# A DLRM tower with a CIN layer: moves by way of DRAM, a sixth picked field, the last layer on VectorE

## The chip, the cores and the metric

One NeuronCore of one Trainium2 chip runs the kernel. The metric is the device time of one execution in microseconds (us): 266.23 us is the median of three runs before the change (265.81 to 267.03).

## What is computed

A batch of 1024 rows has 26 categorical fields (32 numbers each, fetched from tables of 1000 to 125000 rows) and 16 dense numbers. The reference, cut to what matters:

```python
e = stack([tbl_f[ids[:, f]] for f in range(26)], axis=1)              # (1024, 26, 32)
x1 = einsum('bik,bjk,hij->bhk', e, e, W1) + b1                        # h: 128
x2 = einsum('bik,bjk,hij->bhk', x1, e, W2) + b2                       # h: 128
z = concatenate([x1, x2], axis=1).sum(-1)                             # (1024, 256)
h = maximum(concatenate([z, dense_ctx], 1) @ W_top1 + b_top1, 0)      # 512
h = maximum(h @ W_top2 + b_top2, 0)                                   # 256
y = h @ W_top3                                                        # (1024, 1)
```

## The kernel before

Because z sums over k, the second CIN layer becomes a sum over triples of fields with folded weights. The 26 fields are two sets of 13, a (x = 0) and w (x = 1). The batch is eight tiles of 128 rows (`NT`), and each engine runs its own hand-ordered list of instructions, tied to the others by semaphores.

Before the first tile TensorE multiplies W2 by W1 field by field (L1027, 26 fills of a ring of four PSUM banks) and ScalarE empties these into `v`; VectorE folds symmetric entries (`fold_a`, `fold_v`, L602) and packs them, TensorE turns them (L982) and ScalarE empties them into `vt`, the weights of every later tile.

For a tile t:

- GpSimd gathers 21 of the 26 fields with one indirect DMA each (L445), without a pause from tile to tile. The other five (`PICKED`) are tables of 1000 rows that stay in SBUF as three bf16 parts: VectorE compares the ids with row numbers (`choose`, L501), TensorE picks the rows by matmul (`pick`, L904), VectorE adds the three parts (`add_parts`, L509).
- VectorE turns the fields of a set into `xe` (SBUF, L554) and `own` (PSUM, L556), copies half of the block diagonal `bd` of set w (L563), and multiplies pairs of fields within the set (`form_pairs`, L576). ScalarE fills the other six blocks of `bd`.
- TensorE (`tile`, L985): `products` of set a (L865, 32 matmuls), layer 1 of the tile before (L911, L915), `products` of set w, `pick` of the tile after, layer 2 of the tile before (L932), interactions of set a (L879), layer 3 of the tile before (L939), interactions of set w, extra blocks (L885), first order (L893, L895). Products of both sets need the whole of `bd`, so TensorE waits at the tile's start for `pairs_ready`, `bd_ready` (ScalarE) and `bd_by_vector` (L857).
- ScalarE empties the products into `prod` (L722). SyncE then moves rows of `prod` to where spare partitions are (`move_products`): three DMAs and eight of the 14 first-order moves (L399) after set a, one DMA, three into `extra_sb` and six more first-order moves after set w. ScalarE itself issues four small DMAs of the last field (`move_last_field`, L747).

The DVE list of tile t is `choose(t)`, `add_parts(t)`, `form_pairs(0, t)`, `form_pairs(1, t)`. `pick(t)` stands at the end of the products of tile t-1 and `add_parts(t)` waits for it, so each tile has a loop: products, pick, VectorE's chain, products of the next tile.

Of the kernel before, what the change touches and what calls it, by code (L numbers as in the profile page):

```python
# [30 lines left out]
P = 128  # L31
# [11 lines left out]
FIELDS = (3, 5, 6, 8, 9, 10, 11, 12, 0, 1, 2, 4, 7) + tuple(range(NA, NF))  # L43
PICKED = 5
FETCHED = (NA - PICKED, NW)
CHUNKS, CHUNK_ROWS = 8, 125
PARTS = 3

# [104 lines left out]
PICK0_BEFORE = 17  # L153
# [55 lines left out]
def dlrm_kernel(nc, dense, ids, picked_ids, tables, small_tables, wt1, wt1_dense, wt2, columns, w1, w2, out):  # L209
# [7 lines left out]
    with ExitStack() as ctx:  # L217
# [8 lines left out]

        ids_sb = sb("ids_sb", [P, NT, NF], I32)
# [14 lines left out]
        columns_sb = sb("columns_sb", [P, C1 + C2 + C2 + 1])  # L242
        b2k = sb("b2k", [P, 1])
        zero = sb("zero", [P, 1])
# [8 lines left out]
        h2_sb = sb("h2_sb", [P, C2, P])  # L253
        bt1_sb, bt2_sb = columns_sb[:, 0:C1], columns_sb[:, C1:C1 + C2]
        wt3_sb, b2_sb = columns_sb[:, C1 + C2:C1 + 2 * C2], columns_sb[:, C1 + 2 * C2:C1 + 2 * C2 + 1]
# [3 lines left out]
        y_sb = v[0:1, 0:BATCH]  # L259
# [9 lines left out]
        whole = tables_sb[0:CHUNK_ROWS].rearrange("p (f c k) -> p f c k", c=CHUNKS, k=K)  # L269
# [15 lines left out]
        cleared_vec = sem("cleared_vec")  # L285
        ones_set = sem("ones_set")
# [7 lines left out]
        small_ready = sem("small_ready")  # L294
# [3 lines left out]
        zero_ready, bd_cleared = sem("zero_ready"), sem("bd_cleared")  # L298
# [59 lines left out]

        def own_fields(x):

            return own[:, 0:NS * SETS[x]].rearrange("p (s f) -> p s f", f=SETS[x])

        block = ctx.enter_context(nc.Block())

        @block.sync
        def _(sp):
# [13 lines left out]
            def move_first_order(t, w0, w1):  # L380

                for w in range(w0, w1):
                    r, at = prod[ONE_A:ONE_A + NA, 0, FIRST_SLOT[1] + w, :], w * NA
                    if w == 0:
                        parts = [(prod[ROWS[0]:ROWS[0] + NA, 0, ONE_SLOT, :], r)]
                    elif w == 1:
                        n = CROSS_A - NA
                        parts = [(prod[ROWS[0] + NA:P, 0, ONE_SLOT, :],
                                  prod[ONE_A:ONE_A + n, 0, FIRST_SLOT[1] + w, :]),
                                 (prod[ROWS[1]:ROWS[1] + NA - n, 1, ONE_SLOT, :],  # L390
                                  prod[ONE_A + n:ONE_A + NA, 0, FIRST_SLOT[1] + w, :])]
                    elif w < 4:
                        r0 = ROWS[1] + at - CROSS_A
                        parts = [(prod[r0:r0 + NA, 1, ONE_SLOT, :], r)]
                    else:
                        r0 = at - 4 * NA
                        parts = [(cross_sb[r0:r0 + NA, :], r)]
                    for dst, src in parts:
                        sp.dma_start(dst, src).then_inc(cross_in, 16)  # L399

            def move_products(t, last=False):

                if not last:

                    sp.wait_ge(chosen_ready, t + 1)
                    spread_ids(t + 1)
# [6 lines left out]
                move_first_order(t, 0, 7)  # L413
# [3 lines left out]
                for i in range(3):  # L417
                    f = FIRST_SLOT[1] + i
                    sp.dma_start(extra_sb[OWN * i:OWN * i + OWN, :, :],  # L419
                                 prod[IN_W:CROSSED, 1, f:f + 3 * EXTRA - 2:3, :]).then_inc(packed_of_w, 16)  # L420
                move_first_order(t, 7, NW)

            for t in range(NT):
                move_products(t, last=t == NT - 1)

            sp.wait_ge(y_ready, NT)
            sp.dma_start(out.rearrange("b o -> o b"), y_sb).then_inc(out_done, 16)
# [24 lines left out]
        def _(dve):  # L452
# [12 lines left out]
            nc.vector.memset(zero[:], 0.0).then_inc(zero_ready, 1)  # L465
            nc.vector.memset(pairs[:, :, ONE:ONE + 1], 1.0)
            nc.vector.memset(bd[0][:], 0.0).then_inc(cleared_vec, 1)
# [5 lines left out]
            def set_ones(par):  # L473

                for g in range(NG):
                    nc.vector.memset(bd[par][K * g:K * g + K, :, ONE_SLOT, g], 1.0).then_inc(ones_set, 1)

            dve.wait_ge(cleared_vec, 1)
            set_ones(0)

            def split_tables():

                dve.wait_ge(tables_in, 16)
                hi, mid, lo = [small[0:CHUNK_ROWS, :, :, i, :] for i in range(PARTS)]
                rest = whole.rearrange("p f c k -> p c f k")
                nc.vector.tensor_copy(hi, rest).then_inc(split_hi, 1)
# [54 lines left out]
            def transpose_set(x, t, par):  # L541
# [18 lines left out]
                if x == 1 and not first:  # L560

                    for g in range(BD_BY_SCALAR, NG):
                        last = nc.vector.tensor_copy(bd_part(par, 1, g), own_fields(1)[K * g:K * g + K])  # L563
# [519 lines left out]
```

## Time and profile before

| | us |
|---|---|
| median of 3 runs | 266.23 |
| the profiled execution | 265.31 |
| its span in the trace | 263.3 |
| TensorE busy | 234.1 |
| VectorE busy | 172.3 |
| GpSimd busy | 169.6 |
| ScalarE busy | 157.5 |
| first products of tile 0, of tile 1, of tile 7 start at | 40.37, 70.70, 230.54 |

The span runs from the first to the last instruction seen; the device time is 2.0 us longer. The granted TensorE clock is 0.98 of full speed on average. In what follows a picture of one tile is enough for seven of the eight: the stretch from 70.70 to 230.54 us is six like periods, the 40 us ahead of it load and fold weights, and the last tile has an end of its own.

### The profile page before, as it was taken

The page shows a single profiled execution, that of the slowest core. Times are in us where ns is not written, and L with a number is a line of the kernel's source. Part 1 is how long each engine was busy: PE and PEld are TensorE (multiplying, and loading weights), DVE is VectorE, ACT ScalarE, POOL GpSimd, SP SyncE. Part 2 cuts the span into 40 slices and gives each one's busy share as a digit, 9 for nine tenths or more (in the row PEclk, how much of TensorE's full clock was granted, in tenths as well). Part 3 has the DMA queues.
Part 4 walks back from the last instruction along what each step waited for, and adds up shares of the span by engine and source line. Part 5 has one row for each costly group of instructions (what it writes and reads, how often), then busy time and mean ns, then how long its engine had stood idle before and what let it go on. Part 6 is the DMA issues. An engine that isn't in the chain of part 4 may idle for free. (4 is left out here: it accounts for less than half of the span.)

```text
span 263.3 us, 6079 instructions
## 1 busy us (share of the span) xinstructions
PE 234.1 (89%) x2277; PEld 220.1 (84%) x2277; DVE 172.3 (65%) x392; ACT 157.5 (60%) x293; POOL 169.6 (64%) x175
## 2 busy tenths in 40 slices
PE   0799608977999999998999999989999999999986
PEld 0456308976999899998999899979998999899985
DVE  7976989999890789078906991599259915950000
ACT  5366873739657465747674766476647664766313
POOL 2787777787777777777777777777777777100000
PEclk9999965999999999999999999999999999999999
DMA  7942100213312330233123312321332123002200
GB/s 255 358 170 59 15 12 14 48 36 61 67 24 59 71 67 15 68 68 71 12 68 66 68 14 67 66 67 15 68 65 63 18 67 62 18 2 54 55 8 1
DMA packets 16337, 16.21 MB, mean 62 GB/s; under 512 B 5577, under 2 KB 13801, under 8 KB 16194
## 3 DMA queue, kind: packets, MB, share of 16 engines
q1 hardware_dynamic: 9746, 11.82, 16.1%
q0 software_dynamic: 5376, 2.76, 8.0%
q10 hardware_dynamic: 1200, 1.43, 1.6%
q8 instruction: 9, 0.15, 0.2%
q14 instruction: 6, 0.05, 0.1%
HBM read 10.03 MB, written 0.00 MB: 38 GB/s over the span
## 5 line engine op out<-in xcount | busy, mean ns | idle before, releaser
L445 POOL DMA_INDIRECT emb<-in_tbl,ids_now x168 | 168.8, 1005 | 54.9 <-issue 50.9
L865 PE MATMUL ring<-bd,pairs 128*91 128x108 f32 (+1 forms) x1024 | 100.1, 260 | 13.3 <-issue 10.0
L865 PEld LDWEIGHTS ring<-bd,pairs 128*91 128x91 f32 (+1 forms) x1024 | 98.0, 168 | 14.9 <-issue 14.8
L722 ACT ACTIVATE prod<-ring 91x432 f32<-91x432 f32 (+1 forms) x128 | 67.4, 529 | 30.3 <-PE ring L865 29.8
L576 DVE TENSOR_TENSOR pairs<-own,xe 128x896 f32<-128x896 f32 (+1 forms) x64 | 54.1, 913 | 0.3
L722 ACT ACTIVATE bd<-xe 32x416 f32<-32x416 f32 x50 | 48.3, 966 | 9.5 <-DVE xe L554 7.9
L879 PE MATMUL z_ps<-prod,vt 128*128 128x128 f32 x416 | 49.7, 277 | 1.9 <-DMA extra_sb<-prod 1.1
L879 PEld LDWEIGHTS z_ps<-prod,vt 128*128 128x128 f32 x416 | 47.6, 192 | 3.8 <-issue 2.2
L509 DVE TENSOR_REDUCE emb<-h_ps 128x160 f32<-128x480 f32 x8 | 5.2, 656 | 51.1 <-PE h_ps L904 43.2
L501 DVE TENSOR_SCALAR chosen<-ids_across,row_of 125x640 bf16<-125x640 int32 x64 | 31.7, 566 | 0.0
L1027 PE MATMUL ring<-w1s,w2t 128*128 128x365 f32 x52 | 19.8, 539 | 8.9 <-DVE w1s L530 8.4
L1027 PEld LDWEIGHTS ring<-w1s,w2t 128*128 128x128 f32 x52 | 11.0, 220 | 15.9 <-issue 12.1
L761 ACT ACTIVATE h_sb<-h_ps,columns_sb 128x128 f32<-128x128 f32 x14 | 4.4, 364 | 23.5 <-PE h_ps L932 17.1
L722 ACT ACTIVATE v<-ring 128x365 f32<-128x365 f32 x26 | 12.4, 476 | 10.1 <-PE ring L1027 7.8
L602 DVE TENSOR_TENSOR v<-v 128x52 f32<-128x52 f32 (+19 forms) x100 | 16.6, 244 | 1.8 <-ACT v L722 1.7
L554 DVE STREAM_TRANSPOSE xe<-emb 128x416 f32<-128x416 f32 x16 | 14.7, 920 | 3.4 <-DMA emb<-in_tbl,ids_now 2.3
L911 PE MATMUL h_ps<-z_sb,wt_sb 128*128 128x128 f32 x112 | 16.1, 285 | 0.0
L754 ACT ACTIVATE h_sb<-h_ps,columns_sb 128x128 f32<-128x128 f32 x28 | 8.0, 368 | 11.7 <-PE h_ps L915 11.7
L904 PE MATMUL h_ps<-small,chosen 125*128 125x96 bf16 x320 | 14.9, 206 | 0.0
L911 PEld LDWEIGHTS h_ps<-z_sb,wt_sb 128*128 128x128 f32 x112 | 14.7, 192 | 0.0
L904 PEld LDWEIGHTS h_ps<-small,chosen 125*128 125x128 bf16 x320 | 14.5, 98 | 0.3 <-issue 0.2
L932 PE MATMUL h_ps<-h_sb,wt_sb 128*128 128x128 f32 x112 | 14.1, 279 | 0.0
(68 smaller groups left out, 158.3 us busy)
## 6 DMA issues: line engine op xcount, KB each, us to landing
emb<-in_tbl,ids_now POOLq DMA_INDIRECT x168
ids_across<-in_picked_ids SPq DMA_DIRECT2D x8, 320.0 KB, 3.7
extra_sb<-prod SPq DMA_DIRECT2D x24, 78.0 KB
prod<-prod SPq DMA_DIRECT2D x8, 175.5 KB
w2t<-in_L_rec_W SPq DMA_DIRECT2D x1, 1216.0 KB, 10.5
cross_sb<-prod SPq DMA_DIRECT2D x72, 6.5 KB
prod<-prod SPq DMA_DIRECT2D x8, 143.0 KB
wt_sb<-in_W_top SPq DMA_DIRECT2D x2, 512.0 KB, 12.6
```

The costliest lines, as they stand in the source:

```text
L445: pool.indirect_dma_start(out=emb[par][:, K * f:K * f + K], out_offset=None, in_=tables[f][:, :], in_offset=bass.IndirectOffsetOnAxis(ap=i ...
L501: last = nc.vector.tensor_scalar(chosen[0:CHUNK_ROWS, c, :, :].rearrange("p f s -> p (f s)"), ids_across[0:CHUNK_ROWS].rearrange("p f s -> ...
L554: nc.vector.transpose(view(xe, XE0[x], [(1, SETS[x]), (XE, NS)]), blocks).then_inc(xe_ready[x], 1)
L576: return nc.vector.tensor_tensor(view(pairs, ROW0[x] + r, [(NP, NS)] + rows), view(own, own0, [(SETS[x], NS)] + own_steps), view(xe, XE0[x ...
L602: return nc.vector.tensor_tensor(dst, dst, view(v, of, of_dims), ALU.add)
L722: return nc.scalar.activation(dst, src, ACT.Copy)
L865: mm = pe.matmul(tile_bank(t, m)[0:ROWS[x], u * NJ * NG:(u + 1) * NJ * NG], pairs[:, s, ROW0[x]:ROW0[x] + ROWS[x]], bd[par][:, s].rearrang ...
L879: pe.matmul(z_ps[:, 0:P], vt[:, (VT_A, VT_W)[x] + f, :], prod[:, x, FIRST_SLOT[1 - x] + f, :], start=(x, f) == (0, 0), stop=False)
L904: mm = pe.matmul(h1_ps[:, f * PARTS * K:(f + 1) * PARTS * K], chosen[0:CHUNK_ROWS, c, f, :], small[0:CHUNK_ROWS, c, f, :, :].rearrange("p ...
L911: return pe.matmul(dst, wt1_sb[:, k, P * c:P * c + P], z_sb[:, k, :], start=start, stop=stop)
L932: mm = pe.matmul(h2_ps[:, P * c:P * c + P], wt2_sb[:, k, P * c:P * c + P], h1_sb[:, k, :], start=k == 0, stop=k == C1 - 1)
L1027: pe.matmul(ring_of(n)[:, 0:NV], w2t[:, EARLY[n - V_FILL0], :], w1s[:, 0:NV], start=True, stop=True).then_inc(fills, 1)
```

## The change

- `PICKED` is 6: one more field is picked by matmul, one gather less per tile. The sixth field's parts go into `z_ps`; `add_parts` has two reduces. TensorE waits for `picked` before the interactions.
- `form_pairs` from tile 2 on turns set w into `xe` and copies its half of `bd` already within `form_pairs(0)`, ahead of its last product; the copies read `xe` (SBUF), not `own` (PSUM). They are also VectorE's in tile 0. `own` of set w follows after `pairs_ready` of set a.
- Layer 2 has the batch on the partitions (4 matmuls of 256 columns for 8 of 128). Layer 3 leaves TensorE: `finish` on VectorE adds the bias, takes the maximum, multiplies by W_top3 and sums (two instructions per tile). At the very end TensorE turns the eight columns of y and VectorE copies them.
- SyncE writes the 169 first-order rows to a DRAM tensor in one DMA, waits for it, and reads them back in three; it issues the ids of two tiles ahead between; and it issues the last field's four moves, but for the last tile, where ScalarE does.
- Before the first tile: ScalarE rounds the small tables into bf16 (VectorE did), clears `bd` from a small `empty_bd`, and packs the folded weights; `pick(0)` stands after 13 fills, not 17; VectorE's list is in another order.

```diff
-PICKED = 5
+PICKED = 6
-PICK0_BEFORE = 17
+PICK0_BEFORE = 13
+ROUNDED_BEFORE = (1, 9)
...
+            def move_first_order(t):
+                sp.dma_start(cross_rows.rearrange("(w p) c -> p w c", p=NA),
+                             prod[ONE_A:ONE_A + NA, 0, FIRST_SLOT[1]:FIRST_SLOT[1] + NW, :]).then_inc(cross_out, 16)
+                sp.wait_ge(cross_out, (t + 1) * 16)
+                n = CROSS_A + CROSS_W
+                sp.dma_start(prod[ROWS[0]:P, 0, ONE_SLOT, :], cross_rows[0:CROSS_A, :]).then_inc(cross_in, 16)
+                sp.dma_start(prod[ROWS[1]:ROWS[1] + CROSS_W, 1, ONE_SLOT, :], cross_rows[CROSS_A:n, :]).then_inc(cross_in, 16)
+                sp.dma_start(cross_sb[:], cross_rows[n:, :]).then_inc(cross_in, 16)
...
-                move_first_order(t, 0, 7)
+                move_first_order(t)
+                if spread:
+                    sp.wait_ge(chosen_ready, t + 2)
+                    spread_ids(t + 2)
...
-                move_first_order(t, 7, NW)
+                if t < NT - 1:
+                    move_last_field(t)
...
             def add_parts(t, par):
                 dve.wait_ge(picks_done, t + 1)
+                for f0, f1 in ((0, BESIDE_H1), (BESIDE_H1, PICKED)):
+                    last = nc.vector.tensor_reduce(
...
+            def fill_block_diagonal(t, par):
+                dve.wait_ge(xe_ready[1], t + 1)
+                dve.wait_ge(bd_cleared, 1 if isinstance(t, int) and t == 0 else 2)
+                for g in range(BD_BY_SCALAR, NG):
+                    last = nc.vector.tensor_copy(bd_part(par, 1, g), xe_part(1, g))
+                last.then_inc(bd_by_vector, 1)
...
+                if x == 0 and not first:
+                    gathers_landed(1, t, par)
+                    transpose_set(1, t, par)
+                    fill_block_diagonal(t, par)
                 products_of(x, CROSSED, [(N2, N1), (1, N2)], 0, [(1, N1), (0, N2)], N1, [(0, N1), (1, N2)]
                             ).then_inc(pairs_ready[x], 1)
+            def finish(t):
+                dve.wait_ge(h2_done, t + 1)
+                dve.wait_ge(bt2_wt3_in, 16)
+                nc.vector.tensor_tensor(h2_sum, h2_ps[:, 0:H2], bt2_wt3[:, 0:H2], ALU.add).then_inc(h2_added, 1)
+                dve.wait_ge(h2_added, t + 1)
+                nc.vector.scalar_tensor_tensor(h2_sum, h2_sum, 0.0, bt2_wt3[:, H2:2 * H2], ALU.max, ALU.mult,
+                                               accum_out=y_sb[:, bass.ds(t, 1)]).then_inc(y_ready, 1)
...
-            fold_a()
+            split_dense_weights()
             add_parts(0, 0)
             form_pairs(0, 0, 0)
-            split_dense_weights()
+            fold_a()
+            split_dense()
+            fold_w()
             form_pairs(1, 0, 0)
             choose(1)
             fold_v()
...
             def layer2(t):
                 pe.wait_ge(h1_ready, t + 1)
+                if not (isinstance(t, int) and t == 0):
+                    pe.wait_ge(y_ready, t)
+                for k in range(C1):
+                    mm = layer2_of(k)
...
-                if not first:
-                    layer3(t - 1)
                 interactions(t, 1)
```

VectorE's list, from the turn of set a to the last product of that set in an even tile of the loop (`own` is in PSUM, `xe`, `bd`, `emb` in SBUF). Before:

```order
L554 STREAM_TRANSPOSE xe<-emb 128x13x32 [waits pairs_readya,gathered0w]
L556 STREAM_TRANSPOSE own<-emb 128x13x32
L558 REGISTER_ALU
L563 COPY bd<-own 32x32x13 [waits own_ready]
L563 COPY bd<-own 32x32x13
```

These five rows follow the last of the four products of set a. Now:

```order
L579 TENSOR_TENSOR pairs<-own,xe 128x32x3
L550 REGISTER_ALU
L554 STREAM_TRANSPOSE xe<-emb 128x13x32 [waits gathered0w]
L574 COPY bd<-xe 32x32x13 [waits bd_cleared,xe_readyw]
L574 COPY bd<-xe 32x32x13
L579 TENSOR_TENSOR pairs<-own,xe 128x32x42
L558 STREAM_TRANSPOSE own<-emb 128x13x32 [waits pairs_readya]
```

The turn of set w and the two copies now stand ahead of the last product of set a, and the turn into `own` behind it; the copies read `xe`.

SyncE's queue for tile 1 (`cross_rows` is the DRAM tensor). Before:

```order
L409 DMA prod<-prod 22x1664 [waits emptied_s]
L410 DMA prod<-prod 1x16x104
L411 DMA prod<-prod 27x1664
L399 DMA prod<-prod 13x128
L399 DMA prod<-prod 10x128
L399 DMA prod<-prod 3x128
L399 DMA prod<-prod 13x128 x2
L399 DMA cross_sb<-prod 13x128 x3
L416 DMA prod<-prod 10x1664 [waits emptied_s]
L419 DMA extra_sb<-prod 39x4x128 x3
L399 DMA cross_sb<-prod 13x128 x6
```

The ids of the next tile stood ahead of these rows. Now, for the same tile:

```order
L414 DMA prod<-prod 22x1664 [waits emptied_s]
L415 DMA prod<-prod 1x16x104
L416 DMA prod<-prod 27x1664
L397 DMA cross_rows<-prod 13x13x128
L401 DMA prod<-cross_rows 23x128 [waits cross_out]
L402 DMA prod<-cross_rows 29x128
L403 DMA cross_sb<-cross_rows 117x128
L384 DMA ids_across<-in_picked_ids 128x768 [waits chosen_ready]
L425 DMA prod<-prod 10x1664 [waits emptied_s]
L428 DMA extra_sb<-prod 39x4x128 x3
L408 DMA extra_sb<-prod 11x128 x3
L408 DMA extra_sb<-prod 6x128
```

Fourteen first-order moves became four, with a wait between the first and the second; the ids' load moved in from the head of the tile, and the last field's four moves came over from ScalarE.

## Rows read from the trace of the kernel before

**Rows 1.** The page: busy time, share of the span and instructions of each engine.

```profile
PE 234.1 (89%) x2277; PEld 220.1 (84%) x2277; DVE 172.3 (65%) x392; ACT 157.5 (60%) x293; POOL 169.6 (64%) x175
```

**Rows 2.** Timeline, TensorE: start, busy us, what; idle before and releaser in brackets.

```profile
70.70 6.09 PE L865 MATMUL ring<-bd,pairs 128*105 128x108 f32 x64
...
204.15 6.16 PE L865 MATMUL ring<-bd,pairs 128*105 128x108 f32 x64 [0.46 <-DVE bd L563]
...
218.29 1.87 PE L904 MATMUL h_ps<-small,chosen 125*128 125x96 bf16 x40
220.00 2.02 PE L932 MATMUL h_ps<-h_sb,wt_sb 128*128 128x128 f32 x16
...
224.84 0.60 PE L939 MATMUL h_ps<-h_sb,columns_sb 128*1 128x128 f32 x4
225.37 3.17 PE L879 MATMUL z_ps<-prod,vt 128*128 128x128 f32 x26
...
229.72 0.39 PE L895 MATMUL z_ps<-cross_sb,vt 117*128 117x128 f32 x2
230.54 6.14 PE L865 MATMUL ring<-bd,pairs 128*105 128x108 f32 x64 [0.44 <-DVE bd L563]
```

**Rows 3.** Timeline, VectorE, within the same period.

```profile
220.20 0.66 DVE L509 TENSOR_REDUCE emb<-h_ps 128x160 f32<-128x480 f32 x1 [8.36 <-PE h_ps L904]
...
227.00 0.92 DVE L554 STREAM_TRANSPOSE xe<-emb 128x416 f32<-128x416 f32 x1
227.76 0.65 DVE L556 STREAM_TRANSPOSE own<-emb 128x416 f32<-128x416 f32 x1
228.45 1.84 DVE L563 COPY bd<-own 32x416 f32<-32x416 f32 x2
```

**Rows 4.** Groups by line and shape: count, busy us, mean ns, idle before.

```profile
L445 POOL DMA_INDIRECT emb<-in_tbl,ids_now x168 | 168.8, 1005 | 54.9 <-issue 50.9 <-DVE ids_now L462 4.0
...
L563 DVE COPY bd<-own 32x416 f32<-32x416 f32 x14 | 12.8, 917 | 0.3
...
L590 DVE COPY pairs<-own 128x416 f32<-128x416 f32 x8 | 4.8, 594 | 1.2 <-issue 0.6 <-DVE xe L568 0.2
...
L576 DVE TENSOR_TENSOR pairs<-own,xe 128x96 f32<-128x96 f32 x16 | 4.3, 269 | 0.0
...
L642 DVE COPY v<-v 128x351 f32<-128x351 f32 x1 | 0.3, 336 | 0.0
```

**Rows 5.** Busy time by stretch: length, busy (x) of PE, PEld, DVE, ACT, POOL, clock, DMA.

```profile
124.10:150.60 26.50, 25.95 (x274) 25.36 (x274) 17.75 (x30) 16.61 (x32) 20.14 (x21) 1.00 0.26 52
```

**Rows 6.** Timeline, all engines, from the start to the weights' last part.

```profile
1.61 2.94 DVE L467 MEMSET bd<- 128x3456 f32 x1 [0.65 <-issue]
...
20.12 2.85 DVE L602 TENSOR_TENSOR v<-v 128x24 f32<-128x24 f32 x24 [1.73 <-ACT v L722]
...
24.65 5.75 PE L1027 MATMUL ring<-w1s,w2t 128*128 128x365 f32 x18
...
33.33 1.22 DVE L458 TENSOR_TENSOR dense_t<-prod,dense_t 64x1024 fp32r<-64x1024 f32 x1
...
35.50 0.90 DVE L554 STREAM_TRANSPOSE xe<-emb 128x416 f32<-128x416 f32 x1 [0.95 <-DMA emb<-in_tbl,ids_now]
...
36.44 3.83 ACT L722 ACTIVATE bd<-xe 32x416 f32<-32x416 f32 x4 [1.68 <-DVE xe L554]
...
40.37 14.36 PE L865 MATMUL ring<-bd,pairs 128*105 128x108 f32 x128 [9.96 <-issue]
...
59.05 4.13 ACT L722 ACTIVATE vt<-ring 128x512 f32<-128x512 f32 x10 [3.77 <-issue]
```

**Rows 7.** Timeline, TensorE, last tile: the dense part, behind the first-order matmuls.

```profile
255.69 0.64 PE L915 MATMUL ring<-dense_t,wt1d 128*128 128x128 f32 x4
```

**Rows 8.** DMA issues by line: KB each, median us from issue to landing.

```profile
ids_across<-in_picked_ids SPq DMA_DIRECT2D x8, 320.0 KB, 3.7
```

**Rows 9.** Timeline, SyncE's queue, last tile.

```profile
237.27 0.74 SPq L409 DMA_DIRECT2D prod<-prod  x1
```

More of the change, by code:

```diff
@@ L206, in emptied_s_at, with dlrm_kernel @@
     return fills_before(t) + m + 1
-def dlrm_kernel(nc, dense, ids, picked_ids, tables, small_tables, wt1, wt1_dense, wt2, columns, w1, w2, out):
+def dlrm_kernel(nc, dense, ids, picked_ids, tables, small_tables, wt1, wt1_dense, wt2, columns, bt2_and_wt3, w1, w2, out):
     DD, BATCH = dense.shape
@@ L363, in dlrm_kernel, with last_field_parts @@
         block = ctx.enter_context(nc.Block())
+        def last_field_parts():
+            rows = [IN_W + sum(LAST[:b]) for b in range(EXTRA + 1)]
+            return [(extra_sb[3 * OWN:3 * OWN + LAST[b], b, :],
+                     prod[rows[b]:rows[b + 1], 1, FIRST_SLOT[1] + NW - 1, :]) for b in range(EXTRA)]
         @block.sync
@@ L419, in move_products @@
                     sp.dma_start(extra_sb[OWN * i:OWN * i + OWN, :, :],
-                                 prod[IN_W:CROSSED, 1, f:f + 3 * EXTRA - 2:3, :]).then_inc(packed_of_w, 16)
-                move_first_order(t, 7, NW)
[L423 to L427, printed above, removed]
+                                 prod[IN_W:CROSSED, 1, f:f + 3 * EXTRA - 2:3, :]).then_inc(extra_in, 16)
+                if t < NT - 1:
+                    move_last_field(t)
+            sp.wait_ge(chosen_ready, 1)
+            spread_ids(1)
+            move_products(0)
+            sp.wait_ge(fills, TILE1)
+            sp.dma_start(bt2_wt3, bt2_and_wt3.partition_broadcast(P)).then_inc(bt2_wt3_in, 16)
+            move_products(1)
+            for t in range(2, NT):
+                move_products(t, spread=t < NT - 2)
+            sp.wait_ge(y_copied, 1)
+            sp.dma_start(out.rearrange("(t s) o -> t (s o)", s=P), y_rows).then_inc(out_done, 16)
             sp.wait_ge(out_done, 16)
@@ L462, in copy_ids @@
                 nc.vector.tensor_copy(ids_now[par][:], ids_sb[:, bass.ds(t, 1), :]).then_inc(ids_ready[par], 1)
-            nc.vector.memset(zero[:], 0.0).then_inc(zero_ready, 1)
+            nc.vector.memset(empty_bd[:], 0.0).then_inc(empty_cleared, 1)
             nc.vector.memset(pairs[:, :, ONE:ONE + 1], 1.0)
-            nc.vector.memset(bd[0][:], 0.0).then_inc(cleared_vec, 1)
+            dve.wait_ge(empty_cleared, 1)
+            for g in range(NG):
+                last = nc.vector.memset(empty_bd[K * g:K * g + K, ONE_SLOT, g:g + 1], 1.0)
+            last.then_inc(empty_ready, 1)
             nc.vector.memset(w1s[:, ONE_A:AW], 0.0)
@@ L711, in _ @@
                     form_pairs(1, t + u, u)
+                    finish(t + (u - 2))
             for t in range(NT - 2, NT):
@@ L717, in _ @@
                 form_pairs(1, t, t % 2, last=True)
+                finish(t - 2)
+            for t in range(NT - 2, NT):
+                finish(t)
+            dve.wait_ge(y_turned, 1)
+            nc.vector.tensor_copy(y_rows, z_ps[0:NT, 0:P]).then_inc(y_copied, 1)
         @block.scalar
@@ L1007, in tile @@
                     layer2(t - 1)
+                if not last:
+                    pe.wait_ge(picked, t + 2)
                 interactions(t, 0)
-                if not first:
-                    layer3(t - 1)
                 interactions(t, 1)
@@ L1079 @@
     out = nc.dram_tensor("out_y", (batch, 1), F32, kind="ExternalOutput").ap()
-    dlrm_kernel(nc, dense, ids, picked_ids, tables, small_tables, wt1, wt1_dense, wt2, columns, w1, w2, out)
+    dlrm_kernel(nc, dense, ids, picked_ids, tables, small_tables, wt1, wt1_dense, wt2, columns, bt2_and_wt3, w1, w2, out)
     r = run_bass_kernel_spmd(nc, [arrays], core_ids=[0])
```

295 lines of the change are left out of this document (133 added, 162 removed).

## The prediction

> **What bounds the kernel now.** I read the page first: TensorE is busy 234.1 us, 89% of the span [rows 1], so it is the engine to follow. The timeline of TensorE comes next. From the first products of tile 1 at 70.70 to those of tile 7 at 230.54 [rows 2] there are 159.84 us for six periods, 26.64 each; the last is the shortest (204.15 to 230.54: 26.39). Ahead lies a start of 40.37 us in which TensorE stands idle for 9.96 us just before tile 0 [rows 6], and a tile 0 that takes 30.33 us because the weights are still folded; behind lies the last tile, 32.8 us to the end of the span.
>
> Within a period the row that counts is the idle time before the products: 0.44 us, released by VectorE's copy into `bd` [rows 2]. The timeline of VectorE shows the chain behind it. Pick ends at 220.00, where layer 2 starts; VectorE starts its reduce at 220.20 [rows 3], works without a gap until its second copy ends at 230.29 (228.45 + 1.84), and TensorE goes on at 230.54. So the loop is: 14.14 us from the products' start to pick (204.15 to 218.29), 1.71 us of pick, 10.54 us of VectorE's chain. TensorE's own work after pick is nearly as long: 10.54 less the 0.44 of idle time is 10.10 us. GpSimd is the third: it waits for nothing but its own issue behind the first gather [rows 4], so it runs at its rate, and 21 gathers take a stretch of 26.5 us [rows 5], 1.26 each. The three limits lie within 2% of each other; a change that shortens one alone gives little, and this one touches all three.
>
> **The change, part by part, on a period.**
>
> - GpSimd: 20 gathers by 1.26 us are 25.2 us a tile, below every period that comes out below. Zero gain, zero loss, hidden under VectorE's chain.
> - Pick: 48 matmuls for 40, 1.71 x 48/40 = 2.05 us, +0.34, on the path.
> - Layer 3 off TensorE: 224.84 to 225.37 is 0.53 us [rows 2]. Layer 2 streams the same 1024 columns: zero. TensorE's work after pick becomes 10.10 - 0.53 = 9.57 us.
> - VectorE's chain, 10.54 us before. The turn into `own` leaves it: 227.76 to 228.45, -0.69 [rows 3]. The second reduce (96 numbers) enters: not below the 0.27 us of a 96-element product [rows 4], not above the 0.66 us of the reduce of 480 [rows 3]; its work is a fifth of the latter, so 0.27. A copy now waits for the turn of set w itself, which takes 0.92 us while the next instruction used to start after 0.76: +0.16, with the semaphore 0.20.
> - The two copies into `bd`. Before, 0.917 us each for 416 numbers out of PSUM [rows 4]. Out of PSUM without the scattered target the same 416 take 0.594; from SBUF to SBUF 351 numbers take 0.336 [rows 4], half as long per number. Now the source is SBUF. Upper bound 0.92 (the scattered target, every fourth word, alone sets the pace), lower bound 0.40 (0.336 x 416/351: the target costs nothing). I take 0.54, half of the pace before plus the same fixed part of some 0.15, since the rows show two numbers per step wherever both sides are SBUF: 2 x -0.38 = -0.76.
>
> The Trainium skill ("VectorE: DVE Perf Modes", The perf-mode tier table) has fp32 copies inside SBUF at twice the rate, and at the single rate as soon as PSUM is an operand; the copies of rows 4 agree. By it the copies would be 0.2 us or more shorter each, and it speaks for the value taken.
>
> The chain is then 10.54 - 0.69 + 0.27 + 0.20 - 0.76 = 9.56 us, level with TensorE's 9.57. Period: 14.14 + 2.05 + 9.57 = 25.76, say 25.8. Six: 154.8 against 159.84, **-5.0 us**. `finish` (two instructions of 256 numbers, some 0.4 us each) and the longer `choose` fall where VectorE stood idle for 8.36 us [rows 3]: zero.
>
> **SyncE.** Set a is emptied 6.73 us into a tile (237.27 - 230.54). Three moves, then the store at 8.9; with its landing time L the three reads are issued by 8.9 + L + 2.3 (0.74 each [rows 9]), the ids by 0.6 more, the move after set w, three of `extra_sb` and four of the last field 6.5 us more, and the last lands some 1.8 later (an estimate, half of the 3.7 us of rows 8, as these are a hundredth of its size and stay in SBUF): 20.1 + L. TensorE wants the last field at 14.14 + 2.05 + 1.9 + 6.0 = 24.1 (220.00 to 224.84 is layer 2 and one set, half of the rest another). L may be 4.0. The nearest row is a load of 320 KB at 3.7 us [rows 8]; the store is 85 KB. So zero, with little to spare; what covers it is TensorE's other work.
>
> **The start.** `pick(0)` moves four fills and three turns forward; 9 fills take 5.75 us [rows 6], 0.64 each, so with the turns 3.3 us, and VectorE's 2.94 us clear of `bd` no longer delays the first fill (0.6). Against it stand ScalarE's roundings of the tables (0.6 us of stall, my guess: between 0, hidden by the ring of four banks, and 3.3, all of the gain): pick ends at 21.3 instead of 24.65. Then VectorE works without a break: reduces 1.1, set a 6.0, `fold_a` 2.85, dense 1.22, and 2.85 again for `fold_w` [rows 6], to 35.4; the turn of set w started at 35.50 before, so nothing yet. The gathers do not hold it back: before, the turn at 35.50 came at once when the last of 21 had landed [rows 6], so the 20th is there 1.26 us sooner, at 34.2. After the turn ScalarE needed 3.83 us for four blocks [rows 6]; now ScalarE does two of them and VectorE two in 1.1 us behind turns of 2.3: products at 39.0 instead of 40.37, **-1.3**. In tile 0 the packs leave VectorE and go to ScalarE, between its last products and the ten copies that began at 59.05 [rows 6] after 3.77 us of issuing DMAs, which are gone: 2.8 us of packs for 3.7 of issue, some waits in exchange, **-0.4** (bounds -1.0 and +1.0).
>
> **The end.** Before, the dense part of the last tile started 25.15 us after its products (255.69 [rows 7] less 230.54). Without layer 3 (0.53) and the waits for moves that came late, it is 14.14 + 9.57 - 0.1 = 23.6: -1.55. The tail has one ScalarE step, one layer-3 matmul and a copy fewer, two VectorE instructions, a turn and a copy more: +0.3 (0 to +0.8). **-1.3.**
>
> **Sum.** -5.0 - 1.3 - 0.4 - 1.3 = -8.0 us: a span of 255.3, and with the 2.0 us around it 257.3 against the profiled execution's 265.31. That one lay 0.92 below the median of its kernel, so on the scale of the medians 266.23 x 257.3/265.31 = **258.2 us**.
>
> **Rivals.**
>
> 1. *The copies stay at 0.92 us.* The scattered target sets their pace whatever the source. For it: the same 416 numbers took 0.594 with a plain target [rows 4], so the target does cost. The chain is 10.32, the period 26.5, six 159.0 (-0.8); the start gives -1.0 in all; end -1.3: span 260.2, on the medians' scale 263.1. The Trainium skill ("Advanced Engine Details and Errata", Memory Cachelines) says that accesses which hit another 16-byte line each time pay a penalty; every write of these copies does, and by that rule this rival's 263.1 would come out. The rows leave it open, since their one copy inside SBUF has a plain target. Chance 0.27.
> 2. *No net change.* Copies at 0.92, the second reduce at the full 0.66 us and a costlier wait: chain 10.8, period 27.0, six 162.0 (+2.2), which eats start and end: 265 to 266. For it: a short instruction from PSUM has a large fixed part. Chance 0.11.
> 3. *The start slips.* ScalarE's second rounding waits for VectorE's subtraction, and fills wait for ScalarE; if `pick(0)` stays where it was, all of VectorE's list comes 3.6 us later, and with it tile 0 and 1: 261.8. Chance 0.09.
> 4. *Slower: SyncE's queue with its round trip.* Behind the store on that queue stand the ids, the moves after set w and the last field. If the landing time L is over 4.0 us, TensorE waits L - 4.0 in each of seven tiles. All of the 8.0 us are lost from L = 5.2, and at 6 us it is 7 x 2.0 = 14: 272. Against it: the 3.7 us of a larger load. For it: no row shows a store to DRAM. Chance 0.07.
>
> **Numbers.** Forecast 0.46, between 255.5 (copies at 0.40, a start earlier by 1 more, a tail without its +0.3) and 260.5. The range of 8 in 10 reaches over rivals 1 and 3: 255.5 to 265.0. A measurement of this kernel can tell 0.5% (1.3 us) from no change. Faster by more than that: forecast, 1 and 3, 0.82; within it 0.11; slower 0.07.
>
> **What would show it.** The copies at L574: 0.54 or 0.92 us. Idle time before the products of L910: under 0.2 us, or 0.8 in every tile with VectorE named. Periods of 25.8 or 26.5. Pick 0 starting near 19.3. SyncE's three reads issued within 4 us of the store, and no idle time of TensorE before L924 and L931. Products of tile 0 at 39.0. If the period is above 26.7 or the span's start later than before, the prediction is wrong.

## The result, and the profile after

The changed kernel takes 257.26 us (median of four runs, 255.45 to 258.06) against 266.63 us of the kernel before beside it: a ratio of 0.9644 (95% interval 0.9603 to 0.9685). The profiled execution took 257.37 us with a span of 255.3 us; the forecast was 257.3 and 255.3, and 258.2 on the medians' scale. The total is right, but several of the steps under it are not. Executions of one kernel fall into a faster and a slower state; every median below is of the faster ones, and the traces of two kernels (last field by ScalarE alone, the round trip twice) are of slower executions, so a difference that only they show is not put down to the edit.

The page of the kernel after, to be laid beside [rows 1]:

```profile
PE 231.0 (90%) x2246; PEld 218.6 (86%) x2246; DVE 176.3 (69%) x410; ACT 158.0 (62%) x280; POOL 161.5 (63%) x167
```

TensorE's timeline after, over the starts of tiles 0, 1, 6 and 7 (L910 is the products, L950 pick, L984 layer 2, L924 the interactions, L961 the dense part of the last tile):

```profile
41.66 14.38 PE L910 MATMUL ring<-bd,pairs 128*105 128x108 f32 x128 [8.55 <-DVE bd L574]
...
71.71 6.09 PE L910 MATMUL ring<-bd,pairs 128*105 128x108 f32 x64
...
199.09 6.16 PE L910 MATMUL ring<-bd,pairs 128*105 128x108 f32 x64
...
213.23 1.86 PE L950 MATMUL h_ps<-small,chosen 125*128 125x96 bf16 x40
...
215.27 1.96 PE L984 MATMUL h_ps<-wt_sb,h_sb 128*128 128x256 f32 x8
217.07 5.97 PE L924 MATMUL z_ps<-prod,vt 128*128 128x128 f32 x52
222.88 1.06 PE L931 MATMUL z_ps<-extra_sb,vt 128*128 128x128 f32 x8
...
224.21 0.39 PE L941 MATMUL z_ps<-cross_sb,vt 117*128 117x128 f32 x2
224.44 6.16 PE L910 MATMUL ring<-bd,pairs 128*105 128x108 f32 x64
...
247.61 0.64 PE L961 MATMUL ring<-dense_t,wt1d 128*128 128x128 f32 x4
```

Against [rows 2, 6, 7]: tile 0's products start 1.29 us later than before (41.66 for 40.37), tile 0 takes 30.05 us for 30.33, six periods take 152.73 us (224.44 - 71.71) for 159.84, so 25.46 each for 26.64, and the dense part of the last tile comes 23.17 us after its products for 25.15. From there to the end of the span it is 7.7 us for 7.6. So +1.3, -0.3, -7.1, -2.0 and +0.1: together -8.0. No idle time is printed ahead of the products from tile 1 on.

VectorE in the same period, to be laid beside [rows 3]:

```profile
215.48 0.66 DVE L511 TENSOR_REDUCE emb<-h_ps 128x160 f32<-128x480 f32 x1 [6.33 <-PE z_ps L950]
216.05 0.25 DVE L511 TENSOR_REDUCE emb<-z_ps 128x32 f32<-128x96 f32 x1
216.39 0.92 DVE L554 STREAM_TRANSPOSE xe<-emb 128x416 f32<-128x416 f32 x1
...
220.72 0.91 DVE L554 STREAM_TRANSPOSE xe<-emb 128x416 f32<-128x416 f32 x1
221.67 1.11 DVE L574 COPY bd<-xe 32x416 f32<-32x416 f32 x2
222.82 1.56 DVE L579 TENSOR_TENSOR pairs<-own,xe 128x1344 f32<-128x1344 f32 x1
```

The chain from the end of pick (215.27) to the last product of set a (224.38) is 9.11 us, and TensorE goes on at 224.44. The group of the two copies, for [rows 4]:

```profile
L574 DVE COPY bd<-xe 32x416 f32<-32x416 f32 x16 | 9.1, 569 | 0.7 <-issue 0.4
```

The copies take 0.569 us each (0.917 before; 0.54 forecast). SyncE's queue in the same tile shows the round trip: the store is issued at 208.02, the first read at 210.91, so the landing time of the store, the prediction's L, is 2.9 us. Between the third read and the move behind set w the queue is idle for 2.2 us, and for 1.8 us in a tile that also carries a load of ids (tile 5).

```profile
208.02 0.49 SPq L397 DMA_DIRECT2D cross_rows<-prod  x1
210.91 0.23 SPq L401 DMA_DIRECT2D prod<-cross_rows  x1
...
211.51 0.30 SPq L403 DMA_DIRECT2D cross_sb<-cross_rows  x1
213.99 0.76 SPq L425 DMA_DIRECT2D prod<-prod  x1
...
217.44 3.12 SPq L408 DMA_DIRECT2D extra_sb<-prod  x4
```

The start is where the profile reads worse than forecast. TensorE, VectorE and ScalarE of the kernel after, in its first 24 us:

```profile
7.52 5.67 PE L1068 MATMUL ring<-w1s,w2t 128*128 128x365 f32 x10 [7.52 <-DVE w1s L533]
15.88 6.75 PE L1068 MATMUL ring<-w1s,w2t 128*128 128x365 f32 x16 [2.69 <-ACT v L741]
22.47 1.86 PE L950 MATMUL h_ps<-small,chosen 125*128 125x96 bf16 x40
```

```profile
9.60 2.50 DVE L501 TENSOR_SCALAR chosen<-ids_across,row_of 125x768 bf16<-125x768 int32 x4 [2.11 <-DMA ids_across<-in_picked_ids]
12.03 1.79 DVE L494 TENSOR_TENSOR prod<-prod,small 125x1536 f32<-125x1536 f32 x1
```

```profile
13.85 1.53 ACT L741 ACTIVATE small<-prod 125x1536 bf16<-125x1536 f32 x1 [4.26 <-DVE prod L494]
```

ScalarE's second rounding waits 4.26 us for VectorE's subtraction, which stands behind a `choose` half that waits for the ids. ScalarE empties no bank meanwhile, so TensorE stops for 2.69 us. Its clock falls behind the stop. Granted clock (the seventh value of a row, as a share of 2.4 GHz) by stretch:

```profile
12.00:16.00 4.00, 1.31 (x5) 0.59 (x3) 4.00 (x6) 2.15 (x4) 3.25 (x3) 0.96 1.02 389
16.00:20.00 4.00, 4.00 (x8) 2.30 (x9) 3.69 (x5) 2.18 (x6) 3.20 (x3) 0.61 0.44 133
```

### The profile page after: what moved, and what is told of

Same layout as the page of the kernel before. It is cut to its first block, busy times and chain, and to the rows that moved or that the text cites. A ratio compares the mean times of both kernels' runs of the same rounds, so it can differ in the third digit from the quotient of the medians.

```text
span 255.3 us, 5969 instructions
## 1 busy us (share of the span) xinstructions
PE 231.0 (90%) x2246; PEld 218.6 (86%) x2246; DVE 176.3 (69%) x410; ACT 158.0 (62%) x280; POOL 161.5 (63%) x167
## 4 chain that ended last, share of the span: by engine, by line
PE 61%; DVE 3%; issue 1%; DVEq 0%
PE ring L910 28%; PE z_ps L924 14%; PE h_ps L984 5%; PE h_ps L957 5%; PE h_ps L950 3%; PE z_ps L931 2%; DVE pairs L579 1%; PE z_ps L939 1%; PE ring L957 1%; PE z_ps L950 1%; PE h_ps L961 1%; PE z_ps L941 1%; DVE bd L574 1%; DVE xe L554 0%; DVE own L558 0%
## 5 line engine op out<-in xcount | busy, mean ns | idle before, releaser
L460 POOL DMA_INDIRECT emb<-in_tbl,ids_now x160 | 160.7, 1005 | 52.2 <-issue 48.2
L910 PE MATMUL ring<-bd,pairs 128*91 128x108 f32 (+1 forms) x1024 | 100.2, 260 | 8.7 <-DVE bd L574 8.5
L910 PEld LDWEIGHTS ring<-bd,pairs 128*91 128x91 f32 (+1 forms) x1024 | 98.0, 169 | 10.0 <-issue 9.6
L741 ACT ACTIVATE bd<-xe 32x416 f32<-32x416 f32 x48 | 46.7, 973 | 25.7 <-DVE xe L554 25.3
L924 PEld LDWEIGHTS z_ps<-prod,vt 128*128 128x128 f32 x416 | 47.6, 192 | 1.4 <-ACT vt L741 1.1
L924 PE MATMUL z_ps<-prod,vt 128*128 128x128 f32 x416 | 47.8, 276 | 0.9 <-ACT vt L741 0.9
L501 DVE TENSOR_SCALAR chosen<-ids_across,row_of 125x768 bf16<-125x768 int32 x64 | 39.5, 685 | 2.6 <-DMA ids_across<-in_picked_ids 2.1
L1068 PE MATMUL ring<-w1s,w2t 128*128 128x365 f32 x52 | 21.0, 562 | 10.2 <-DVE w1s L533 7.5
L626 DVE TENSOR_TENSOR v<-h_ps,v 128x256 f32<-128x256 f32 x8 | 3.3, 416 | 21.4 <-PE h_ps L984 21.4
L634 DVE TENSOR_TENSOR v<-v 128x52 f32<-128x52 f32 (+16 forms) x100 | 16.9, 245 | 0.2
L984 PE MATMUL h_ps<-wt_sb,h_sb 128*128 128x256 f32 x64 | 15.6, 387 | 0.0
L803 ACT ACTIVATE h_sb<-h_ps,columns_sb 128x128 f32<-128x128 f32 x28 | 8.0, 368 | 11.7 <-PE h_ps L961 11.7
L950 PE MATMUL h_ps<-small,chosen 125*128 125x96 bf16 x320 | 14.9, 206 | 0.0
L950 PEld LDWEIGHTS h_ps<-small,chosen 125*128 125x128 bf16 x320 | 14.5, 98 | 0.3 <-issue 0.2
L741 ACT ACTIVATE v<-ring 128x365 f32<-128x365 f32 x26 | 11.7, 476 | 4.4 <-PE ring L1068 2.7
```

Source lines behind the costliest of these rows:

```text
L460: pool.indirect_dma_start(out=emb[par][:, K * f:K * f + K], out_offset=None, in_=tables[f][:, :], in_offset=bass.IndirectOffsetOnAxis(ap=i ...
L501: last = nc.vector.tensor_scalar(chosen[0:CHUNK_ROWS, c, :, :].rearrange("p f s -> p (f s)"), ids_across[0:CHUNK_ROWS].rearrange("p f s -> ...
L634: return nc.vector.tensor_tensor(dst, dst, view(v, of, of_dims), ALU.add)
L741: return nc.scalar.activation(dst, src, ACT.Copy)
L910: mm = pe.matmul(tile_bank(t, m)[0:ROWS[x], u * NJ * NG:(u + 1) * NJ * NG], pairs[:, s, ROW0[x]:ROW0[x] + ROWS[x]], bd[par][:, s].rearrang ...
L924: pe.matmul(z_ps[:, 0:P], vt[:, (VT_A, VT_W)[x] + f, :], prod[:, x, FIRST_SLOT[1 - x] + f, :], start=(x, f) == (0, 0), stop=False)
```

## The experiments

All are made from the changed kernel. Ratios are to the kernel before on the same chip.

**The order of VectorE's list, and the copies' source.** Two kernels put back the old order (set w is turned and copied behind all products of set a); the second also reads `own` in PSUM.

```diff
-                first = isinstance(t, int) and t < 2
+                first = True
```

and, in the second alone:

```diff
-                    last = nc.vector.tensor_copy(bd_part(par, 1, g), xe_part(1, g))
+                    last = nc.vector.tensor_copy(bd_part(par, 1, g), own_fields(1)[K * g:K * g + K])
```

> Every tile turns and copies set w only after the pairs of set a are released, as tiles 0 and 1 do; the copies still read SBUF. Nothing is left out. If VectorE's chain is level with TensorE's work, the turn into own and the wrap (some 1.2 us) come back onto the path: period 25.46 -> 26.6, time of the changed kernel +6 to +7 us (264), with about 1.1 us of idle time before the products of each tile. If TensorE alone bounds with slack behind it, the period grows by less than 0.5 us (+0 to +3 us).

> As the run with the old order, but the two copies into bd read own in PSUM, as before the change. If the source sets the pace: 0.92 us a copy instead of 0.57, and another 0.7 us per period, +5 us in all against the run with the old order. If something else made the copies short (the place in the list), they stay at 0.57 us and the time is that of the other run.

Old order: 264.3 us, ratio 0.9901 (0.9859 to 0.9943). With the PSUM source: 269.35 us, 1.012 (1.0045 to 1.0195), slower than the kernel before. The products' start in tile 6 and the copies' group, first of the old order, then with the PSUM source:

```profile
204.77 6.16 PE L910 MATMUL ring<-bd,pairs 128*105 128x108 f32 x64 [1.02 <-DVE bd L574]
```

```profile
L574 DVE COPY bd<-xe 32x416 f32<-32x416 f32 x16 | 9.0, 562 | 1.6 <-issue 1.5
```

```profile
209.17 6.16 PE L910 MATMUL ring<-bd,pairs 128*105 128x108 f32 x64 [1.77 <-DVE bd L574]
```

```profile
L574 DVE COPY bd<-own 32x416 f32<-32x416 f32 x16 | 14.4, 902 | 1.6 <-issue 1.5
```

Mean periods are 25.46 (the change), 26.63 (old order) and 27.32 (PSUM source too). The last step, 0.68, is twice 902 less 562 ns: two copies on the path, at their full price. The scattered target is the same in both, so it does not by itself set the pace of a copy inside SBUF, and rival 1 is excluded. The Trainium skill ("VectorE: DVE Perf Modes", The perf-mode tier table) has the PSUM operand as what keeps a copy at the single rate; by that rule the copies from SBUF are the shorter ones, and the trace agrees, with 0.562 us for 0.902. The scattered target costs something in both cases: 0.902 us against the 0.594 of a plain target out of PSUM [rows 4], and 0.562 us for 416 numbers inside SBUF, where the kernel before copies 468 numbers to contiguous runs in 0.379:

```profile
L646 DVE COPY w2t<-v 128x468 f32<-128x468 f32 x1 | 0.4, 379 | 0.0
```

The Trainium skill ("Advanced Engine Details and Errata", Memory Cachelines) names a penalty for accesses that hit another 16-byte line each time; the trace agrees that there is one, and the 0.562 decides against the size that rival 1 gave it, a copy that stays at 0.92. The order step, 1.18 us a tile, is more than the order of the kernel before would cost, since the put-back list has the two turns of 96 numbers ahead of the copies, which [rows 3] had not.

**Which of the two is the bound now.** One kernel gives TensorE four more records of 0.11 us ahead of the interactions, the other gives VectorE's chain one more reduce of 96 numbers, into a spare tile.

```diff
+                for f in range(0 if x else 2):
+                    pe.matmul(z_ps[:, 0:P], vt[:, VT_A, :], prod[:, 0, FIRST_SLOT[1], :], start=True, stop=True)
```

```diff
+                nc.vector.tensor_reduce(
+                    spare[:].rearrange("p (f k) -> p f k", k=K),
+                    picked_parts(0, 1).rearrange("p (f i k) -> p f k i", i=PARTS, k=K), mybir.AxisListType.X, ALU.add)
```

> Two extra 128-column matmuls ahead of the interactions of set a in every tile, 0.45 us of TensorE's time behind pick (their sum is thrown away; nothing is left out). If TensorE's work bounds or is level with VectorE's chain: +0.40 to +0.45 us per period, +3 us in all. If VectorE's chain bounds with slack for TensorE: under +1 us.

> One extra reduce of 96 numbers (0.25 us) at the head of VectorE's chain in every tile, into a tile that nobody reads; nothing is left out. If the chain is level with TensorE's work: idle time of 0.15 to 0.25 us before the products, +1 to +2 us in all. If TensorE bounds with slack: no change.

TensorE's extra: 259.57 us, 0.9762 (0.9685 to 0.9839). VectorE's: 258.73 us, 0.9719 (0.9649 to 0.9788). TensorE with its own extra:

```profile
200.33 0.39 PE L943 MATMUL z_ps<-cross_sb,vt 117*128 117x128 f32 x2
200.55 6.08 PE L910 MATMUL ring<-bd,pairs 128*105 128x108 f32 x64
```

and with VectorE's:

```profile
172.02 0.39 PE L945 MATMUL z_ps<-cross_sb,vt 117*128 117x128 f32 x2
172.75 6.16 PE L914 MATMUL ring<-bd,pairs 128*105 128x108 f32 x64 [0.35 <-DVE pairs L583]
```

With the extra matmuls every period is 25.71 or 25.72, the step from the last first-order matmul to the products is 0.22 in each tile and the first row of products 6.08 or 6.09: TensorE never waits. Its own work is thus 25.71 - 0.44 = 25.27 us a tile. In the changed kernel that step is 0.23 to 0.53 and the row 6.16, and the period 25.35 to 25.57. The extra reduce takes 0.18 us of VectorE's time and lengthens the mean period by 0.19 (25.65 for 25.46). So VectorE's chain still sets the period, by 0.2 us over TensorE, in waits too short to be printed; that is also why TensorE's extra 0.44 us lengthened the period by 0.26 and not by the 0.40 to 0.45 expected.

**The sixth picked field.** `PICKED` is 5 again, with one reduce; the rest of the change stays.

> One field less is picked by matmul, so GpSimd gathers 21 fields per tile again; the second reduce is gone. TensorE's work per period falls by 0.34 us and VectorE's chain by 0.3. If GpSimd's rate (21 x 1.26 = 26.5 us) now bounds: periods of 26.3 to 26.6 us, VectorE waiting for gathers, +4 to +6 us against the changed kernel. If gathers have slack: -2 us.

263.86 us, 0.9914 (0.9871 to 0.9958). VectorE before the turn of set w, tile 7:

```profile
226.69 0.91 DVE L554 STREAM_TRANSPOSE xe<-emb 128x416 f32<-128x416 f32 x1 [1.57 <-DMA emb<-in_tbl,ids_now]
```

Periods are 26.65 on average, the pace of 21 gathers [rows 5], and VectorE waits 12.0 us in all for the last gather of set w. So the gather that the change drops is worth 1.2 us a tile once the order has changed. In the kernel before, too, VectorE waited for that gather in tiles 1 to 4, and no longer behind them:

```profile
120.56 0.93 DVE L554 STREAM_TRANSPOSE xe<-emb 128x416 f32<-128x416 f32 x1 [0.32 <-DMA emb<-in_tbl,ids_now]
```

The start of this run says what the sixth field costs there. With five tables to round and compare, TensorE's stop in the fills is 1.12 us for 2.69, no slower clock follows it, `pick(0)` starts at 19.47 and tile 0's products at 38.85.

**Who moves what.** Three kernels: ScalarE issues the last field's moves again, with the trip through DRAM as in the change (first diff); the same with the 14 direct first-order moves of the kernel before (both diffs); and the direct moves with the last field still on SyncE, ahead of the last six of them (the second diff alone).

```diff
-                if t < NT - 1:
-                    move_last_field(t)
...
-                if last:
-                    move_last_field(t)
+                move_last_field(t)
```

```diff
-                move_first_order(t)
+                move_first_order(t, 0, 7)
...
+                move_first_order(t, 7, NW)
```

> ScalarE issues the last field's four moves in every tile, as before the change; SyncE does not. ScalarE's queue has 3 to 4 us of idle time there, so: the same time within 0.3%. Should ScalarE's fill of bd come late through it, up to +1 us per period.

> SyncE moves the first-order rows in 14 direct DMAs as before, no DRAM; ScalarE issues the last field. In the trace of before the last of the 14 was issued 23.3 us into the tile and landed at 25; TensorE now wants them at 24.5. If that is so: 0.3 to 0.8 us idle before the first-order matmuls per tile, +2 to +6 us. If the round trip by DRAM is worth nothing: the same time.

> The change with the 14 direct first-order moves of the kernel before in place of the trip through DRAM; SyncE keeps the last field's four moves, behind them. In the run with ScalarE issuing the last field, SyncE's last first-order move is issued 23.9 us into a tile and TensorE goes on 1.7 us later. Theory (the two parts of the change belong together: the trip frees the queue that the last field needs): the last field's last move is issued 3.1 us later, at 27.0, and lands at 28.7; TensorE wants it 23.8 us into the tile, so it waits 4.9 us in each of seven tiles: 285 to 295 us, with a DMA named before the extra blocks. Rival (transfers overlap, and the queue is not what holds TensorE): 265 us as with ScalarE issuing.

Last field by ScalarE: 258.84 us, 0.9712 (0.9627 to 0.9798); its interval overlaps that of the change, so the total settles little. The trace (of an execution of 261.76 us) says where a difference can be: the six periods are 25.50 on average, as in the change, but tile 0 takes 32.76 us for 30.05. There ScalarE issues the four moves ahead of its blocks of `bd`:

```profile
66.05 1.35 ACTq L796 DMA_DIRECT2D extra_sb<-prod  x1
...
67.44 2.30 ACTq L796 DMA_DIRECT2D extra_sb<-prod  x3
69.78 5.87 ACT L739 ACTIVATE bd<-xe 32x416 f32<-32x416 f32 x6 [3.19 <-issue]
```

TensorE waits 1.57 us for those blocks, and 1.38 us in the next kernel, where ScalarE issues the same moves. Another 1.4 us of the difference is 13 turns at the lower clock (3.01 us for 1.61) behind an idle time of 2.42. That part is not the edit's: a second trace of the changed kernel itself has the same row.

```profile
61.65 3.01 PE L1023 MATMUL ring<-ident,v 128*128 128x128 f32 x13 [2.62 <-ACT v L741]
```

With direct moves as well: 265.12 us, 0.9942 (0.9894 to 0.999). TensorE and SyncE's queue of this kernel, tile 5:

```profile
203.84 0.71 PE L948 MATMUL z_ps<-prod,vt 128*128 128x128 f32 x4 [0.81 <-DMA cross_sb<-prod]
```

```profile
197.39 4.78 SPq L414 DMA_DIRECT2D cross_sb<-prod  x6
```

TensorE waits 6.0 us for `cross_sb`: 0.70 to 0.81 in each of tiles 1 to 5 and 2.20 in the last; in tile 6, whose queue carries no load of ids, it does not wait. The median lies 6.3 above the kernel that differs in the direct moves alone. The last of 14 moves is issued at 202.17 and TensorE goes on 1.67 us later. In tile 6 of the kernel before the last of them is issued 23.4 us into the tile, since the ids are loaded outside these moves, and TensorE asks for them at 25.1, so they are on time by 0.1 us (in its tile 1 they are late, with 0.28 us of idle time printed); now TensorE asks at 24.7. The shorter period would be given back here, and the trip through DRAM prevents it.

Direct moves with the last field on SyncE: 293.49 us, 1.1027 (1.0974 to 1.108).

```profile
220.00 1.06 PE L943 MATMUL z_ps<-extra_sb,vt 128*128 128x128 f32 x8
224.41 0.71 PE L951 MATMUL z_ps<-prod,vt 128*128 128x128 f32 x4 [3.35 <-DMA cross_sb<-prod]
...
225.18 7.75 PE L922 MATMUL ring<-bd,pairs 128*105 128x108 f32 x64
```

Periods are 30.6, 5.1 more, where I had expected a wait of 4.9 us. The size agrees, the make-up does not, so the agreement is luck: the expectation put the last field's moves behind all 14, and the edit puts them ahead of the last six. The wait stands at the first-order matmuls and costs 3.5 us; another 1.6 is the clock, as 64 records of products take 7.75 us behind it, not 6.16. SyncE can take over the last field only because the first-order moves are four and not 14.

**The round trip, twice.**

```diff
+                sp.wait_ge(cross_out, (2 * t + 1) * 16)
+                sp.dma_start(cross_rows.rearrange("(w p) c -> p w c", p=NA),
+                             prod[ONE_A:ONE_A + NA, 0, FIRST_SLOT[1]:FIRST_SLOT[1] + NW, :]).then_inc(cross_out, 16)
-                sp.wait_ge(cross_out, (t + 1) * 16)
+                sp.wait_ge(cross_out, (2 * t + 2) * 16)
```

> The store to DRAM and the wait for it are done twice in a row in each tile; the data are the same. This adds one landing time L = 2.8 us to SyncE's queue. Theory (the queue has 2.2 us of idle time behind the reads, where it waits for set w to be emptied, and the last field lands some 0.6 us before TensorE wants it): the queue is 1.0 us late in tiles with a load of ids and TensorE waits 0.3 to 0.5 us in each: periods of 25.8, 258 to 261 us. The prediction's rival 4 as it priced the trip (slack of L = 4.0 us, beyond it every microsecond costs TensorE one): L is now 5.6 in all, 1.6 in each of seven tiles, 268 to 270 us.

255.87 us, 0.9608 (0.9566 to 0.9651), beside 257.13 us (0.9609) of the changed kernel on the same chip: in the time the second trip cannot be told from nothing. SyncE's queue in tile 5, which has a load of ids (the trace is of an execution of 259.79 us):

```profile
184.99 0.50 SPq L397 DMA_DIRECT2D cross_rows<-prod  x1
...
190.48 0.23 SPq L404 DMA_DIRECT2D prod<-cross_rows  x1
...
191.85 0.76 SPq L428 DMA_DIRECT2D prod<-prod  x1
```

The first read comes 5.5 us after the first store, and the idle time ahead of the move behind set w is gone. TensorE waits 0.18 us for a move into `prod` in tile 1 and 0.25 and 0.24 for `extra_sb` in tiles 2 and 4. Periods are 25.61 to 25.85 in tiles 1 to 4, 25.36 in tile 5 and 25.35 in tile 6, which has no load of ids. So at L = 5.5 us TensorE waits a few tenths in some tiles and not at all in others, where the prediction's threshold of 4.0 would have cost 1.5 us in each.

**The stall in the first fills.** VectorE's subtraction, for which ScalarE waits, goes ahead of the `choose` half in front of it. It was run twice, the second time beside the changed kernel on the same chip.

```diff
-            choose(0, 0, CHUNKS // 2)
             subtract_part(0)
-            choose(0, CHUNKS // 2)
+            choose(0, 0, CHUNKS // 2)
             subtract_part(1)
+            choose(0, CHUNKS // 2)
```

> VectorE subtracts the rounded tables before it compares the first ids, so it does not wait for the ids' DMA with ScalarE's second rounding behind it. If that wait made pick(0) late: ScalarE's idle time of 4.3 us before the second rounding shrinks to about 1.5, TensorE's stall of 2.7 us after the fifth fill goes, pick(0) starts at 19 to 20 us instead of 22.5, products of tile 0 at 39 instead of 41.7, and the whole is 2 to 3 us shorter (254.5). If the fills' slow pace is what counts: under 1 us.

> The kernel with VectorE's two subtractions ahead of the choose half that follows each, once more. Theory (the stall of 2.7 us and the clock that falls behind it are real and gone, tile 1 gives 1.5 back as set w's last gather is late): 255.3 us, 0.992 of the changed kernel on the same chip, and less scatter since no clock falls. Rival (the first run was luck): the same as the changed kernel.

> The changed kernel once more, beside the next one on the same chip: 257.3 us, between 255.4 and 258.1; span 255.3, or 253.5 if the clock does not fall behind the stall in the first fills.

It took 255.33 us, 0.9595 (0.9524 to 0.9665), and then 254.58 us, 0.9539 (0.9498 to 0.9581), where the changed kernel took 257.13 us, 0.9609 (0.9572 to 0.9646): the fastest kernel of this study, 1.0% under the change. TensorE in the first run, whose span is 253.2 us:

```profile
7.46 10.72 PE L1068 MATMUL ring<-w1s,w2t 128*128 128x365 f32 x26 [7.46 <-DVE w1s L533]
18.02 1.87 PE L950 MATMUL h_ps<-small,chosen 125*128 125x96 bf16 x40
...
38.13 14.49 PE L910 MATMUL ring<-bd,pairs 128*105 128x108 f32 x128 [9.47 <-DVE bd L574]
...
69.69 6.16 PE L910 MATMUL ring<-bd,pairs 128*105 128x108 f32 x64 [1.52 <-DVE bd L574]
```

The 13 fills run without a stop (0.42 us of one is left in the second run), pick starts 4.45 us sooner and tile 0's products 3.53 us sooner. Of that 1.5 is lost again at tile 1, where VectorE waits 2.26 us for the last gather of set w: with a start this early GpSimd is the bound in tile 0. The scatter did not shrink as expected: its six runs spread over 252.95 to 256.36, those of the changed kernel over 255.33 to 258.43.

## Why the prediction was right, and where it was not

The forecast of 258.2 us holds because errors of +2.7 us (start and tile 0) and -2.7 us (periods, end and tail) cancel. That they cancel is luck. By the prediction's own last sign ("or the span's start later than before") its account of the start was wrong: tile 0's products came at 41.66, later than the 40.37 of before. The mechanism of the periods, on which most of the gain rests, is what the experiments bear out.

- **The periods: the right mechanism, several terms of the sum too cautious.** Forecast -5.0, measured -7.1. The chain from pick to products was put at 9.56 us and is 9.17. By the rows: the copies gave 0.69 (0.76 forecast), the turn of set w cost 0.19 (0.20), the turn into `own` gave 0.69 (0.69); but the second reduce costs 0.16 and not 0.27, since it fills a wait between reduce and turn, the products of set a and the turns lose 0.17 of small gaps, and the step from VectorE's last instruction to the products is 0.06 and not 0.25. TensorE's work behind pick was put at 9.57 and is 9.17 as well: the wait ahead of the products of [rows 2] was 0.59 us, not the printed 0.44 (0.82 from the start of the last first-order matmuls to the products, where 0.23 is enough), and layer 3 gave 0.72, not 0.53, since it had also cut the interactions in two: 6.00 us before, 5.81 now. That the two limits come out level was right.
- **GpSimd, "zero gain".** Wrong as a statement on the gather: with 21 gathers the period is 26.65. It was wrong of the kernel before as well, whose VectorE waits 0.56, 0.34, 0.32 and 0.16 us for the last gather of set w in tiles 1 to 4: the prediction read its chain, without a gap, from tile 7. The sum was not touched, as it took the new period from VectorE's chain, which the dropped gather makes possible. The order and the sixth field are worth 1.2 us a tile each when one alone is taken away, and the copies' source 0.7 behind the old order; they don't add up to the 1.2 that the whole change gives, because whichever is missing becomes the bound.
- **The start: wrong sign.** Forecast -1.3, measured +1.3. The step that failed is the 0.6 us of stall behind ScalarE's roundings: it was 2.69 us and drew 1.6 us of slower clock behind it, so `pick(0)` started at 22.47 and not 19.3. Rival 3 named this mechanism at 0.09 and was given too little; its condition, that `pick(0)` stays where it was, came nearly true (22.47 for 22.95 before). The link that was not followed: the subtraction stands behind a `choose` that waits 2.11 us for a DMA. The two runs with the subtraction first show it. The run with five picked fields, where `pick(0)` starts at 19.47, shows a second link: the sixth field lengthens the roundings, subtractions and `choose` halves on this path, and the sum had no term for that. The rest of the step held: from the first reduce to the turn of set w 13.7 us (14.1 forecast), from there to the products 3.3 (3.6).
- **Tile 0** gave 0.3 us (0.4 forecast), **the end** 2.0 for 1.55 and **the tail** cost 0.1 for 0.3. The end's surplus is that of a period.
- **SyncE** costs nothing, as forecast. L is 2.9 us, and a doubled trip is nearly free. The prediction's 20.1 + L was too long: the three reads and the ids hold the queue for 1.4 us (190.48 to 191.85 in the doubled trip), not 2.3 + 0.6, as a read is issued in 0.23 to 0.30 us where I had taken 0.74. With 1.4 in their place the last field lands at 18.6 + L and rival 4's threshold becomes 5.5 and not 4.0, an estimate from these rows that fits the doubled trip. The same short reads are why the queue stands idle until set w is emptied.
- **Rivals 1 and 2** fell with the copies at 0.569 us; the target's own cost, which rival 1 argued from, is real but smaller than it took it to be.

## What to carry to other kernels

Where several engines are within a few per cent of each other, take each part of a change away alone: its worth is the distance to the next bound, and the parts don't sum. Before a step is handed to an engine that also drains a ring, follow its inputs through the queue of the engine that makes them, to the last DMA. A round trip through DRAM in a few large transfers is cheaper than many small moves when the queue that issues them is the scarce thing.

## What the runs showed of the hardware

- A stop of TensorE can cost more than its length, and the length does not say whether it will. Behind 2.69 us of idle time the granted clock was 0.61 of 2.4 GHz from 16 to 20 us and 16 records of fills took 6.75 us; in the run with the extra reduce a stop of 3.42 us was followed by a clock of 1.00 and the same records took 5.14. Ten traces have this stop, of 2.3 to 3.6 us: in six the clock from 16 to 20 us is 0.57 to 0.63 and pick starts at 22.4 to 22.5 (among them one with a stop of 3.64), in two it is 1.00 and pick starts at 20.8 (stops of 3.42 and 3.44), in two 0.50 and 23.9 (2.93 and 3.09). The runs of the changed kernel lie in two groups, near 255.4 and from 257.0 on; that these are outcomes of the same stop is what the traces suggest, not shown for each run.
- GpSimd's gathers slow down while VectorE folds weights inside SBUF. A gather takes 0.94 us on the median; the four issued from 51.88 on, beside the fold from 49.86 to 61.07, took 1.89, 2.88, 1.89 and 2.44. The Trainium skill ("GPSIMD Engine Reference", Specifications) names VectorE instructions with two SBUF inputs as those that contend for GpSimd's port; by that rule the fold, whose inputs are both in `v`, holds gathers up, and the trace agrees: beside the pair products from 64.43 on, which have one input in PSUM, gathers take 0.94 and 0.95 us, and beside the two shorter folds between 31.36 and 38.44 up to 1.33. One such gather, and the fold of VectorE, in the kernel after:

```profile
54.06 2.88 POOL L460 DMA_INDIRECT emb<-in_tbl,ids_now  x1 [0.30 <-issue]
```

```profile
49.86 11.21 DVE L634 TENSOR_TENSOR v<-v 128x52 f32<-128x52 f32 x52
```
